# VectorE takes the first row statistics earlier and forms the LSTM kernel's head-and-tail sums

### What does this kernel compute?

```python
def layer0(features, A, W1, b1, g1, be1, W2, b2, g2, be2):
    A_norm = A + eye(n)
    deg = sum(A_norm, 0) + sum(A_norm, 1) - diagonal(A_norm)
    A_hat = A_norm * rsqrt(deg)[:, None] * rsqrt(deg)[None, :]
    agg = einsum('nm,bmd->bnd', A_hat, features).reshape(-1, d)
    h = relu(batchnorm(agg @ W1.T + b1, g1, be1))
    return batchnorm(h @ W2.T + b2, g2, be2).reshape(b, n, -1)

def layer1(x, adj, Wg0, bg0, Wg1, bg1, Wih, Whh, bih, bhh):
    h = relu(einsum('ts,bsh->bth', adj, x @ Wg0 + bg0))
    h = relu(einsum('ts,bsh->bth', adj, h @ Wg1 + bg1))
    for p in range(1, 5):                  # LSTM over windows of p rows
        wins = h[:, :nw * p].reshape(Bv * nw, p, Hd)       # nw = Tv // p
        last = lstm_last(Wih[p - 1], Whh[p - 1], bih[p - 1], bhh[p - 1], wins)
        h = h.at[:, arange(nw) * p + (p - 1), :].set(last.reshape(Bv, nw, Hd))
    return h

h = relu(layernorm(x))                     # x: 32 graphs x 256 rows x 128, float32
x = x + layer0(h, adj, ...)
h = relu(layernorm(x))
x = x + layer1(h, adj, ...)
```

### Which lines change?

SyncE no longer waits for x; VectorE waits for each load itself. The statistics of the first group move on VectorE from behind the preparation of the adjacency matrix to the place between the degree sums and the scaling by them, and seven of the ten small operations on them move from GpSimd to VectorE; GpSimd keeps the power and the two operations behind it. All eight sums of head and tail are formed on VectorE, in its program order, at the first unit after the group is finished, at most two ahead of the rows that were added to x.

```diff
-            for n in range(len(LOADS)):
-                sp.wait_ge(ld_x[n], 16 * TT)
-                sp.sem_inc(x_landed, 1)
...
+                if n == 0:
+                    half_r, v4, less_mean2 = (lnt1[:, c, t, rows] for t in (2, 4, 5))
+                    pool.wait_ge(st_ready, 1)
+                    link(pool.tensor_tensor(half_r, v4, powers[:, 0:RG], ALU.pow))
+                    pool.tensor_tensor(shift1[:, c, rows], less_mean2, half_r, ALU.mult)
+                    pool.tensor_scalar(rstd1[:, c, rows], half_r, 2.0, None, ALU.mult).then_inc(stat_ready, 1)
+                    pool.wait_ge(stat_ready, 1)
+                else:
+                    layernorm_stats(n, lnst1[:, c, rows, :], [lnt1[:, c, t, rows] for t in range(6)],
+                                    rstd1[:, c, rows], shift1[:, c, rows])
...
-            for g in range(LAST_G):
-                pool.wait_ge(h_done, UNIT[g, LAST] + 1)
-                if g >= SUMS:
-                    pool.wait_ge(out_ps, g - SUMS + 1)
-                pool.tensor_tensor(h_sum[:, g % SUMS, :], h_hi[:, g, :].bitcast(F32), h_lo[:, g, :].bitcast(F32),
-                                   ALU.add).then_inc(sum_ready, 1)
...
             dve.tensor_tensor(total, total, diag, ALU.subtract).then_inc(var_ready, 1)
+            def load_stats(n, c, first, graphs):
+
+                dve.wait_ge(ld_x[n - 1], 16 * TT)
+                for b in range(first, first + graphs):
+                    for t in range(TT):
+                        m = (b // GB * TT + t) * GB + b % GB
+                        last = dve.bn_stats(lnst1[:, c, m, :], x_row[:, t, c * CB + b, :])
+                return last
+
+            def first_rows(c, rows):
+
+                stats = lnst1[:, c, rows, :]
+                mean2, diff, both_, sq, v4, less_mean2 = (lnt1[:, c, t, rows] for t in range(6))
+                even, odd = stats[:, :, 1], stats[:, :, 4]
+                dve.tensor_tensor(mean2, even, odd, ALU.add)
+                dve.tensor_tensor(diff, even, odd, ALU.subtract)
+                link(dve.tensor_tensor(both_, stats[:, :, 2], stats[:, :, 5], ALU.add))
+                dve.tensor_tensor(sq, diff, diff, ALU.mult)
+                dve.tensor_scalar(less_mean2, mean2, -1.0, None, ALU.mult)
+                link(dve.tensor_scalar(v4, both_, 4.0 / D, 4.0 * EPS, ALU.mult, ALU.add))
+                dve.tensor_tensor(v4, v4, sq, ALU.add).then_inc(st_ready, 1)
+
+            link(load_stats(1, 0, 0, GB))
+            first_rows(0, slice(0, RG))
             link(dve.tensor_copy(a_norm[:, :, :], raw_a[:, :, :]))
...
-            load_stats(1, 0, 0, GB).then_inc(st_ready, 1)
             load_stats(2, 0, GB, GB).then_inc(st_ready, 1)
...
+            def sum_parts(g):
+
+                dve.wait_ge(h_done, UNIT[g, LAST] + 1)
+                if g >= SUMS:
+                    dve.wait_ge(out_ps, g - SUMS + 1)
+                dve.tensor_tensor(h_sum[:, g % SUMS, :], h_hi[:, g, :].bitcast(F32), h_lo[:, g, :].bitcast(F32),
+                                  ALU.add).then_inc(sum_ready, 1)
...
             before = None
+            finished, summed, added = 0, 0, 0
             for g, n in ORDER:
+                while summed < min(finished, added + SUMS):
+                    sum_parts(summed)
+                    summed += 1
                 if n is None:
                     if before and g in AT_END:
 
                         finish(*before)
                         before = None
-                        dve.wait_ge(h_done, UNIT[LAST_G, LAST] + 1)
-                        dve.wait_ge(out_ps, LAST_G - SUMS + 1)
-                        dve.tensor_tensor(h_sum[:, LAST_G % SUMS, :], h_hi[:, LAST_G, :].bitcast(F32),
-                                          h_lo[:, LAST_G, :].bitcast(F32), ALU.add).then_inc(last_sum_ready, 1)
+                        finished += 1
+                        while summed < min(finished, added + SUMS):
+                            sum_parts(summed)
+                            summed += 1
                     add_result(g)
+                    added += 1
                     continue
```

More of the change, by code:

```diff
@@ L155, in gnn_lstm_kernel @@
         ld_x = [sem(f"ld_x{n}") for n in range(len(LOADS))]
-        x_landed = sem("x_landed")
         const_ready = sem("const_ready")
@@ L181, in gnn_lstm_kernel @@
         c_ready, tc_ready, h_done = sem("c_ready"), sem("tc_ready"), sem("h_done")
-        sum_ready, last_sum_ready = sem("sum_ready"), sem("last_sum_ready")
+        sum_ready = sem("sum_ready")
         out_ps, row_ready = sem("out_ps"), sem("row_ready")
@@ L366, in _ @@
                 c, rows = LN_ROWS[n]
-                layernorm_stats(n, lnst1[:, c, rows, :], [lnt1[:, c, t, rows] for t in range(6)],
-                                rstd1[:, c, rows], shift1[:, c, rows])
+                if n == 0:
[8 more added lines that the diff above has]
+                                    rstd1[:, c, rows], shift1[:, c, rows])
                 for g in range(first // GB, (first + graphs) // GB):
@@ L573, in rows_out @@
             def rows_out(g):
[L575 to L578, removed]
+                pe.wait_ge(sum_ready, g + 1)
                 v = h_sum[:, g % SUMS, :].rearrange("p (t b) -> p b t", b=GB)
@@ L1051, in _ @@
                     finish(*before)
+                    finished += before[1] == LAST
                     before = None
```

### Where does the old version spend its time?

How to read it: one execution, slowest core, us unless ns; L and a number is a source line. 1 busy time by engine, 2 the same in 40 slices (tenths; PEclk the granted TensorE clock), 3 DMA queues, 4 the chain that set the end, 5 groups by cost and what they waited for, 6 DMA issues and landing times.

```text
span 509.0 us, 7760 instructions
## 1 busy us (share of the span) xinstructions
PE 441.1 (87%) x2725; PEld 389.3 (76%) x2725; DVE 381.1 (75%) x771; ACT 307.9 (60%) x545; POOL 115.5 (23%) x238
## 2 busy tenths in 40 slices
PE   2088997994499999999999999999789999999962
PEld 1077884443499998997688999999667889999962
DVE  3669888888375866546986877867999678687685
ACT  1257766924638354639966866766768577586640
POOL 1799800002644537200000000002410000000050
PEclk9999999998699999999999999999999999999996
DMA  9820000000000000000000000000112000000005
GB/s 247 214 68 1 0 0 1 1 0 0 0 1 1 1 0 2 1 0 1 1 1 0 1 1 1 2 1 0 38 52 78 0 1 0 1 3 1 0 1 165
DMA packets 21597, 11.31 MB, mean 22 GB/s; under 512 B 655, under 2 KB 21566, under 8 KB 21566
## 3 DMA queue, kind: packets, MB, share of 16 engines
q1 hardware_dynamic: 21484, 10.88, 7.8%
q10 hardware_dynamic: 82, 0.02, 0.0%
HBM read 6.71 MB, written 4.19 MB: 21 GB/s over the span
## 4 chain that ended last, share of the span: by engine, by line
PE 49%; DVE 30%; ACT 9%; POOL 6%; issue 3%; SPq 2%; DVEq 0%; ACTq 0%; POOLq 0%
PE ps L392 13%; PE ps L394 12%; PE ps L393 12%; ACT gate L758 6%; PE ps L472 5%; DVE gate L1006 5%; DVE h_lo L1074 3%; DVE gate L1059 3%; DVE cell L1057 3%; DVE h_hi L1068 3%; SPq L275 2%; DVE gate L1065 2%; DVE cell L1071 2%; POOL lnt L347 2%; DVE x_row L1032 2%
## 5 line engine op out<-in xcount | busy, mean ns | idle before, releaser
L758 ACT ACTIVATE gate<-ps,lbias 128x256 f32<-128x256 f32 (+2 forms) x312 | 159.8, 583 | 65.5 <-PE ps L394 39.2
L392 PE MATMUL ps<-h_hi,wl_hi 128*128 128x256 f32 (+2 forms) x312 | 104.8, 336 | 4.6 <-DVE h_lo L1074 3.9
L393 PE MATMUL ps<-h_lo,wl_hi 128*128 128x256 f32 (+2 forms) x312 | 102.8, 329 | 0.0
L394 PE MATMUL ps<-h_hi,wl_lo 128*128 128x256 f32 (+2 forms) x312 | 102.7, 329 | 0.0
L384 POOL TENSOR_TENSOR h_sum<-h_hi,h_lo 128x1024 f32<-128x1024 f32 x7 | 18.9, 2696 | 271.2 <-DVE h_lo L1074 264.4
L392 PEld LDWEIGHTS ps<-h_hi,wl_hi 128*128 128x128 f32 x312 | 59.2, 190 | 13.2 <-DVE h_lo L1074 8.4
L394 PEld LDWEIGHTS ps<-h_hi,wl_lo 128*128 128x128 f32 x312 | 59.1, 189 | 4.5
L393 PEld LDWEIGHTS ps<-h_lo,wl_hi 128*128 128x128 f32 x312 | 59.2, 190 | 4.0
L1059 DVE TENSOR_TENSOR gate<-gate 128x256 f32<-128x256 f32 (+2 forms) x48 | 26.8, 558 | 46.6 <-ACT gate L758 46.6
L392 PE MATMUL ps<-mid_hi,wl_hi 128*128 128x256 f32 (+2 forms) x192 | 59.8, 311 | 0.0
L393 PE MATMUL ps<-mid_lo,wl_hi 128*128 128x256 f32 (+2 forms) x192 | 59.7, 311 | 0.0
(11 more groups left out here) (147 smaller groups left out, 964.0 us busy)
## 6 DMA issues: line engine op xcount, KB each, us to landing
out_dram<-x_row SPq DMA_DIRECT2D x16, 256.0 KB, 2.6
x_row<-in_x_dram SPq DMA_DIRECT2D x6, 512.0 KB, 7.2
x_row<-in_x_dram SPq DMA_DIRECT2D x4, 256.0 KB, 4.2
raw_l<-in_L_gnn_Wih_dram SPq DMA_DIRECT2D x4, 256.0 KB, 3.8
raw_l<-in_L_gnn_Whh_dram SPq DMA_DIRECT2D x3, 256.0 KB, 5.1
raw_a<-in_adj_dram SPq DMA_DIRECT2D x1, 256.0 KB, 2.8
raw<-in_L_gnn_W_dram SPq DMA_DIRECT2D x2, 128.0 KB, 3.4
raw_g<-in_L_gnn_Wg_dram SPq DMA_DIRECT2D x2, 64.0 KB, 2.0
```

Source lines behind the costliest of these rows:

```text
L392: pe.matmul(dst, w_hi, m_hi, start=start, stop=False, skip_group_check=True)
L393: pe.matmul(dst, w_hi, m_lo, start=False, stop=False, skip_group_check=True)
L394: return pe.matmul(dst, w_lo, m_hi, start=False, stop=stop, skip_group_check=True)
L758: act.activation(gate[:, q, f, 0:cols], ps[:, 4 * (u % 2) + f, 0:cols], ACT.Tanh if f == 2 else ACT.Sigmoid, bias=lbias[:, col:col + 1]).t ...
```

### How long did it take before?

| | us |
|---|---|
| time, median of 3 runs (lowest to highest) | 510.41 (510.3 to 512.38) |
| profiled execution: its own time | 510.83 |
| its span | 509.0 |
| TensorE busy | 441.1 (87%) |
| VectorE busy | 381.1 (75%) |
| ScalarE busy | 307.9 (60%) |
| GpSimd busy | 115.5 (23%) |
| TensorE busy from 0 to 24.3 us of the span | 2.63 |
| VectorE busy from 360 to 395 us | 34.24 |
| TensorE busy from 395 to 480 us | 83.53 |
| VectorE busy from 480 to 509 us | 20.92 |
| issue to landing of a 256 KB load of x (first two pieces), median | 4.2 |

### Did it help?

The kernel now needs 3.0% less time.

| | before | changed |
|---|---|---|
| time, median of 4 runs each | 510.6 us (510.3 to 512.38) | 496.03 us (494.16 to 497.22) |
| ratio | | 0.9704, 95% interval 0.966 to 0.9748 |
| profiled execution, its own time | 510.83 us | 494.16 us |
| its span | 509.0 us | 492.3 us |

The kernel became faster by about 15.1 us (1 - 0.9704, of 510.6 us; by the interval 12.9 to 17.4 us; the medians differ by 14.6 us). 498.1 us was predicted; the profiled execution is the quickest of the changed kernel's four.

What follows compares the result with a forecast made beforehand. Chains of waits were taken to bound the three touched places, TensorE the stretches between. From 510.4 us, 7.3 us for the start and 5 us for the sums were subtracted, giving 498.1 us, between 494.5 and 502.5.

Steps and rivals of the forecast that it cites:

- The first piece of x has long landed: Start: a 256 KB load lands a median 4.2 us after issue, so x is there by about 6 us.
- The early start: Start: statistics begin near 6.9 us, 6.9 us earlier; first aggregation near 17 us instead of 24.30 us; 7.3 us gained.
- The seven small operations: Start: seven small operations on the statistics leave GpSimd for VectorE at about equal cost.
- the adjacency work: Start: preparation of the adjacency matrix, now behind the small operations, still ends before the first head.
- a later wait: Rival: it eats the early start, and unheld VectorE gets seven 1.22 us sums more; 519 us, chance of slower 0.02.
- TensorE bounds the stretches between: Between the touched places TensorE is the bound, so what is gained ahead of them is kept.
- A sum on GpSimd holds VectorE: LSTM stage: while GpSimd forms a sum, a VectorE operation takes 2.79 us instead of 0.60 us, 2.56 us at the end.
- The sums' gain: LSTM stage: about 5 us back, 2 to 2.5 in the middle and nearly 3 at the end.
- 13.4 us of held operations: LSTM stage: seven GpSimd sums hold VectorE about 1.5 to 2.2 us each; seven own sums, 8.5 us, replace this.

### Why was the prediction right, and which terms were off?

**Main cause.** Two independent things make most of the 15.1 us. The first aggregation starts at 16.55 us and not at 24.30 us: 7.75 us, of which 5.3 us come from VectorE no longer waiting for a semaphore that SyncE can raise only after it has issued its loads, and 2.45 us from the statistics' new place and the move of seven small operations together. And GpSimd forms no sums any more while VectorE is the bound, so VectorE's operations are no longer held: 7.1 to 7.3 us, counting the stores that drain sooner. With the start alone changed the kernel took 502.55 us and with the sums alone moved 504.61 us, both against 509.73 us; the two ratios multiply to 0.9731, or 13.7 us, which lies inside the interval of the whole change (0.966 to 0.9748). Another 1.7 us between the two profiled spans, 509.0 and 492.3 us, stay open (below).

**The first piece of x has long landed.** The forecast held that the load was there by about 6 us and that only SyncE's queue kept VectorE waiting. That held: the statistics start at 6.94 us with no idle time. With nothing but the wait moved to VectorE, the first aggregation came at 19.00 us in place of 24.30, and the kernel took 504.59 us; 5.3 of the 7.75 us are this wait.

**The early start was sized 7.3 us and measured 7.75 us; two steps inside it were off.** The statistics were to start 6.9 us earlier and did so by 6.84 us; for the rest of the 7.3 us the forecast named no amount. The seven small operations were put at equal cost on either engine. They take 0.90 us on VectorE (8.61 to 9.51 us) and took 1.59 us on GpSimd (15.50 to 17.09 us), and GpSimd's next product for the shift takes 0.20 us instead of 0.67 us: VectorE's subtraction for the tail of the adjacency matrix, which ran beside the longer one, no longer falls on it. The other way, the adjacency work was to end before the first head. It does not: the head was ready at 14.85 us, VectorE got to its tail at 15.28 us, which costs 0.43 us. That the total came out so close is in part luck, as these slips pull in opposite directions.

**Nothing takes the early start back.** The forecast named a later wait that would eat it as its rival, and held that TensorE bounds the stretches between. From the first cell state of the LSTM stage to the first sum TensorE is busy for 115.55 of 117.7 us, before and after, and this stretch is 117.6 to 117.8 us long in the traces of all six kernels timed. The offset is handed on.

**A sum on GpSimd holds VectorE.** The forecast read this from single operations of 2.5 to 2.8 us. It held, and was shown by adding the cause again: with seven further sums on GpSimd into a tile that nobody reads, the changed kernel took 509.6 us, 13.6 us more, and the operation behind VectorE's own sum took 2.62 us instead of 0.42 us. So the holding costs this time by itself, with nobody waiting for the sum's result. The Trainium skill states the mechanism in "SBUF — State Buffer", section "SBUF: two separate sides": VectorE and GpSimd have one pair of ports to the core's memory in common; a GpSimd operation and a VectorE operation in a two-port mode or with two inputs from that memory take it as an exclusive lock for the whole operation, and the later one waits. This case agrees: in the kernel before, the four held products of 256 columns, 0.42 us long when not held, end 0.28 to 0.29 us after GpSimd's sum does. It also works the other way, as one of these further sums on GpSimd takes 3.43 us when VectorE's sum of 1.23 us started just ahead of it while the shortest of the seven takes 2.62 us.

**The sums' gain was the mis-sized term: 5 us forecast, 7.1 to 7.3 us measured.** The forecast set 13.4 us of held operations against seven whole sums of 1.22 us. In the rows of the kernel before, the held operations are 7.7 us longer than free ones in the middle (1.86, 2.64, 2.38 and 2.88 us in place of 0.42, 0.69, 0.28 and 0.69) and 5.7 us at the end (1.86, 2.56 and 2.55 us in place of 0.42 each); less 1.22 us a sum that is 2.8 and 2.0 us. The forecast had split it into 2 to 2.5 us in the middle and nearly 3 us up to the last addition; 3.3 and 2.1 us were measured. One reason for the 3.3 us is seen at the first sum of the kernel before and of the changed kernel:

```profile
351.11 2.40 POOL L384 TENSOR_TENSOR h_sum<-h_hi,h_lo 128x1024 f32<-128x1024 f32 x1 [144.38 <-DVE h_lo L1074]
351.93 1.86 DVE L1059 TENSOR_TENSOR gate<-gate 128x256 f32<-128x256 f32 x1 [0.90 <-ACT gate L758]
```

```profile
341.67 1.23 DVE L1039 TENSOR_TENSOR h_sum<-h_hi,h_lo 128x1024 f32<-128x1024 f32 x1
342.81 0.42 DVE L1080 TENSOR_TENSOR gate<-gate 128x256 f32<-128x256 f32 x1
```

VectorE had waited 0.90 us for ScalarE's gates before the first held operation, and the first sum now fills that wait, so it does not cost its full length. The first of the last three sums fills such a wait too, but there VectorE loses about as much again: the transposes of group 7 follow its sum, and VectorE waits 0.94 us for them. The largest miss is that the forecast had no term for the stores. The additions to x of four groups used to come in one go, and eight stores formed one train; now a sum lies between two groups, the stores are spread, and the time from the last addition to the end falls from 5.8 to 3.9 us.

**What stays open.** The stretch between the first aggregation and the LSTM stage is 207.3 to 210.8 us long in six traces, and the changed kernel's own runs go from 494.16 to 497.22 us. In the profiled executions this stretch was 1.7 us shorter with the change than before it. Most of that, 1.5 us, lies between the first and the last addition to x of the first layer: 51.3 us before and with the sums alone moved, 49.7 to 49.8 us in the four kernels in which VectorE waits for x itself. Where TensorE takes up the aggregation there, its granted clock was 0.63 and 0.66 over 3 us in the former two (from 138.3 and 140.75 us), partly the lower level, and 0.97 to 1.00 in the latter four. So these 1.5 us go with the clock; that the early start brings them about was not shown.

### What carries over to other kernels?

Let the engine that uses a load wait for it: a semaphore that the issuing engine passes on comes only after all the issues queued ahead of it, 13.7 us into this kernel for data that was used without waiting at 6.9 us. Before work goes to an idle GpSimd, look at VectorE's operations at the same moment; a sum of 2.4 us there held VectorE for 1.4 to 2.2 us, and VectorE forms it itself in 1.22 us. Where the last results are stored, count the stores that drain behind the last addition as well: with a sum of 1.22 us between two groups' additions this drain fell from 5.8 to 3.9 us, so a part of what the sums cost there came back.

### What did the runs show of the hardware that was not expected?

- A cast with one input was held by GpSimd as well: VectorE's CAST to the head takes 2.31 us beside a sum that GpSimd forms for nobody and 0.29 us without one, and in the kernel before 2.38 us beside GpSimd's third sum.
- VectorE can hold GpSimd as well: of GpSimd's seven sums for nobody, the four that started just behind VectorE's own sum took 3.33 to 3.43 us, the other three 2.62 to 2.70 us.
- The granted clock of TensorE behind the first batch normalisation was 1.00 in four of the six traces (the kernel before, the changed one, the start alone changed, and the sums for nobody) and 0.83 over 10.3 us in the other two (the sums alone moved, and VectorE's own wait alone), with the same program there; the stretch from there to the end of the second normalisation's statistics was 35.0 to 35.1 us in the former and 36.8 us in the latter.
